# Feed-forward norms in column parts, with the order of flag, products, merges and small loads changed

### What is the reference?

```python
x = x + cross_attention(layernorm(x), ctx, Wq, Wk, Wv, Wo)  # 32 query heads, 8 key heads of 128, rotary, tanh cap 30
h = layernorm(x)
x = x + (silu(h @ (gate_t * gate_s).T) * (h @ (up_t * up_s).T)) @ (down_t * down_s).T    # 512 -> 1792 -> 512, factors -1, 0, 1
x = x + patch_attention(layernorm(x), ctx, key_mask, Wq1, Wk1, Wv1, Wo1)    # 8 heads of 8, 4 patches of 128 columns, exact gelu
h = layernorm(x)
x = x + h @ W.T + bias + sum_e coeffs[e] * scales[e] * (h @ A[e].T) @ Bf[e].T    # 16 experts of rank 16
```

### Which lines change?

- Loads: the low-rank factors and their scales are asked for after tile ("o", 5) instead of after ("q", 6). The key mask and the small constants have a semaphore of their own and are asked for ahead of the gate scales.
- Last attention step: two heads of the previous output projection ahead of the value product, the third behind it, instead of three ahead.
- Norm before the feed-forward: subtraction, transposes, high and low part in two column halves; the first merge's sum is copied out by ScalarE and added to W by GpSimd, where VectorE added it from PSUM.
- Feed-forward: down products in two column halves, each into a bank of its own; the flag's product comes ahead of the last two chunks' down products; the last products are ordered so that the left half ends first. Scaling, sum and statistics after it run by halves.
- Tail: the sum of the second attention is copied out ahead of the last high part of W; column sums are ordered anew.

```diff
@@ sync queue: loads
-                if TILES[n] == ("q", NKV - 2):
+                if TILES[n] == ("o", NKV - 3):
                     sp.wait_ge(tile_used, AT["v", 1] + 1)
                     sp.dma_start(cs[:], io["lora_cs"]).then_inc(cs_in, 16)
...
+            sp.dma_start(qk_const[:], io["qk_const"]).then_inc(key_in, 16)
+            sp.dma_start(key_mask[:], spread(io["key_mask"], D)).then_inc(key_in, 16)
             sp.wait_ge(tile_used, AT["q", NKV - 2] + 1)
             sp.dma_start(gate_s[:, 0:FF], spread(io["gate_s"], FF)).then_inc(gate_s_in, 16)
...
-            sp.dma_start(qk_const[:], io["qk_const"]).then_inc(v1_in, 16)
-            sp.dma_start(key_mask[:], spread(io["key_mask"], D)).then_inc(v1_in, 16)
@@ GpSimd, after the last feed-forward weights are asked for
+            pool.wait_ge(w1_in, 16)
+            pool.wait_ge(merge_out, 1)
+            nc.gpsimd.tensor_tensor(w1[:, 0, :], w1[:, 0, :], o1_cols, ALU.add).then_inc(w_full, 1)
@@ ScalarE, norm before the feed-forward
-            act.wait_ge(x_tr, 2)
-            nc.scalar.activation(xnT_s[0][:], heads_of(t_ps), ACT.Copy).then_inc(x_out, 1)
+            act.wait_ge(rope_add, len(ROPES))
+            act.wait_ge(merge_mm, 1)
+            nc.scalar.activation(o1_cols, merge_ps[0], ACT.Copy).then_inc(merge_out, 1)
+            for n in range(2):
+                act.wait_ge(x_tr, 2 + n)
+                nc.scalar.activation(xnT_s[0][:, 2 * n:2 * n + 2, :], pair_of(xnT_ps[n]), ACT.Copy).then_inc(x_out, 1)
@@ ScalarE, tail
-            merged_hi(3)
             act.wait_ge(o1_mm, 2)
             nc.scalar.activation(o1_cols, o1_ps, ACT.Copy).then_inc(o1_out, 1)
+            merged_hi(3)
@@ VectorE, norms
-                    nc.vector.tensor_scalar(xn[:], rows, mv[:, 0:1], None, ALU.subtract).then_inc(ln_xn, 1)
+                    for side in SIDES:
+                        nc.vector.tensor_scalar(xn[:, side], rows[:, side], mv[:, 0:1], None, ALU.subtract).then_inc(ln_xn, 1)
...
-            second_part_of_rows(2, t_ps)
+            for n in range(2):
+                half = slice(2 * n, 2 * n + 2)
+                dve.wait_ge(x_out, 2 + n)
+                nc.vector.tensor_tensor(xnT_s[1][:, half, :], pair_of(xnT_ps[n]), xnT_s[0][:, half, :].bitcast(F32), ALU.subtract).then_inc(x_lo, 1)
@@ VectorE, feed-forward
                 if c == 1:
-                    merged(0)
+                    seen_keys()
...
-            nc.vector.tensor_copy(flag[:], bank[6][0:1, 0:1]).then_inc(flag_set, 1)
-
-            dve.wait_ge(v1_in, 16 * 5)
-            nc.vector.tensor_scalar(seen[:], key_mask[:], 0.0, None, ALU.is_gt).then_inc(seen_set, 1)
-            dve.wait_ge(seen_set, 1)
-            nc.vector.tensor_scalar(seen[:], seen[:], qk_const[:, 4:5], qk_const[:, 5:6], ALU.mult, ALU.add).then_inc(seen_set, 1)
+            nc.vector.tensor_copy(flag[:], bank[0][0:1, 0:1]).then_inc(flag_set, 1)
...
-            dve.wait_ge(fast.y2_mm, 1)
-            nc.vector.tensor_tensor(ffn_out, y2_ps, down_s[:], ALU.mult).then_inc(y2_scaled, 1)
-            dve.wait_ge(y2_scaled, 1)
-            dve.wait_ge(x_done, 1)
-            nc.vector.tensor_tensor(x, x, ffn_out, ALU.add).then_inc(x_done, 1)
-
-            dve.wait_ge(x_done, 2)
+            for n, side in enumerate(SIDES):
+                dve.wait_ge(fast.y2_mm, n + 1)
+                nc.vector.tensor_tensor(ffn_out[:, side], y2_ps[n], down_s[:, side], ALU.mult).then_inc(y2_scaled, 1)
+                dve.wait_ge(y2_scaled, n + 1)
+                dve.wait_ge(x_done, 1)
+                nc.vector.tensor_tensor(x[:, side], x[:, side], ffn_out[:, side], ALU.add).then_inc(x_done, 1)
+                dve.wait_ge(x_done, n + 2)
+                nc.vector.bn_stats(stats[:, n, :], x[:, side]).then_inc(ln_stat, 1)
@@ TensorE, last attention step
-                    output(g - 1, range(0, G - 1))
+                    output(g - 1, range(0, G - 2))
                 attend(g)
...
+                if g == NKV - 1:
+                    output(g - 1, range(G - 2, G - 1))
                 turn_outputs(g)
@@ TensorE, norm before the feed-forward
             merge(0)
-            transpose_rows(1, t_ps)
-            keep_warm(3)
+            transpose_halves()
+            keep_warm(2)
@@ TensorE, feed-forward
+            def contract_side(c, n, tiles):
+
+                c0, w = CHUNKS[c]
+                pe.wait_ge(w_in["down"][c], 16)
+                if c == 0:
+                    pe.wait_ge(x_done, 1)
+                for t in tiles:
+                    pe.wait_ge(fast.h_lo, c0 // P + t + 1)
+                    for m in range(2):
+                        last = nc.tensor.matmul(y2_ps[n], hT[m][:, c % 2, t, :], part_of("down", c)[:, t * D:(t + 1) * D][:, SIDES[n]],
+                                                start=(c == 0 and t == 0 and m == 0), stop=(c == len(CHUNKS) - 1 and t == tiles[-1] and m == 1))
+                return last
...
-                turn_hidden(ffn, len(CHUNKS) - 1)
-                contract(ffn, len(CHUNKS) - 2)
-                if not ffn.general:
-                    flag_of_all()
-                contract(ffn, len(CHUNKS) - 1)
+                LAST = len(CHUNKS) - 1
+                turn_hidden(ffn, LAST)
...
+                    flag_of_all()
+                    contract_side(LAST - 1, 0, range(KT))
+                    contract_side(LAST - 1, 1, range(KT // 2))
+                    contract_side(LAST, 0, range(KT // 2)).then_inc(ffn.y2_mm, 1)
+                    contract_side(LAST - 1, 1, range(KT // 2, KT))
+                    contract_side(LAST, 1, range(KT // 2)).then_inc(ffn.y2_mm, 1)
@@ TensorE, tail
-                column_sums([(0, 0), (0, 1)])
+                column_sums([(0, 0), (0, 1), (1, 0)])
...
-                column_sums([(0, 2), (1, 0), (1, 1), (1, 2)])
+                column_sums([(0, 2), (1, 1), (1, 2), (0, 3)])
...
-                column_sums([(0, 3), (1, 3)]).then_inc(columns_mm, 1)
+                column_sums([(1, 3)]).then_inc(columns_mm, 1)
```

More of the change, by code:

```diff
@@ L78, in build @@
         allowed, empty, seen_q, keep = sb("allowed", [P, S]), sb("empty", [P, S]), sb("seen_q", [P, S]), sb("keep", [P, 1])
-        stats, mv, mv1, rstd, shift = sb("stats", [P, 6]), sb("mv", [P, 2]), sb("mv1", [P, 2]), sb("rstd", [P, 1]), sb("shift", [P, 1])
+        stats, mv, mv1, rstd, shift = sb("stats", [P, 2, 6]), sb("mv", [P, 2]), sb("mv1", [P, 2]), sb("rstd", [P, 1]), sb("shift", [P, 1])
         xn = sb("xn", [P, D])
@@ L154, in build @@
         q_ps, t_ps, s_ps, o_ps, ot_ps, y_ps, kv_ps = bank[0], bank[1], bank[2], pair, bank[5], bank[6], bank[7]
+        pair_of = lambda b: b.rearrange("p (k s) -> p k s", k=KT // 2)
         heads_of = lambda b: b.rearrange("p (h j) -> p h j", h=G)
-        gate_ps, up_ps, ht_ps, y2_ps = [bank[0], bank[2]], [bank[3], bank[4]], [bank[1], bank[5]], bank[7]
+        SIDES = [slice(0, D // 2), slice(D // 2, D)]
+        gate_ps, up_ps, ht_ps, y2_ps = [bank[0], bank[2]], [bank[3], bank[4]], [bank[1], bank[5]], [bank[7][:, 0:D // 2], bank[6][:, 0:D // 2]]
+        xnT_ps = [bank[1][:, 0:D // 2], bank[2][:, 0:D // 2]]
         merge_ps = [bank[5], bank[0], bank[7], bank[3]]
@@ L164, in build @@
         part_in = [[sem(f"tile{n}_part_in{i}") for i in range(PARTS[n])] for n in range(len(WHOLE))]
-        (early_in, tables_in, ctx_in, small_in, v1_in, gate_s_in, up_s_in, down_s_in, w1_in, cs_in, lora_a_in, lora_b_in, stored) = [
-            sem(n) for n in "early_in tables_in ctx_in small_in v1_in gate_s_in up_s_in down_s_in w1_in cs_in lora_a_in lora_b_in stored".split()]
+        (early_in, tables_in, ctx_in, small_in, key_in, v1_in, gate_s_in, up_s_in, down_s_in, w1_in, cs_in, lora_a_in, lora_b_in, stored) = [
+            sem(n) for n in "early_in tables_in ctx_in small_in key_in v1_in gate_s_in up_s_in down_s_in w1_in cs_in lora_a_in lora_b_in stored".split()]
         piece_in = [sem(f"piece_in{n}") for n in range(2)]
@@ L378, in _ @@
                 nc.gpsimd.memset(v1_cols[:, :, g * HG:(g + 1) * HG, COLS // 2 * g + DH1:COLS // 2 * g + DH1 + 1], 1.0).then_inc(v1_ones, 1)
-            pool.wait_ge(v1_in, 16 * 5)
+            pool.wait_ge(key_in, 16 * 2)
             for p in range(NP):
@@ L395, in _ @@
             pool.wait_ge(v1_mm, 1)
-            pool.wait_ge(ln_xn, 3)
+            pool.wait_ge(ln_xn, 5)
             nc.gpsimd.tensor_copy(gelu1[E1:E1 + 1, :], key_mask[E1:E1 + 1, :]).then_inc(mask_row, 1)
@@ L400, in _ @@
             pool.wait_ge(x_centre_done, 1)
-            pool.wait_ge(merge_out, 1)
+            pool.wait_ge(merge_out, 2)
             pool.wait_ge(w_full, 2)
@@ L547, in merged_hi @@
                 nc.scalar.activation(w1_hi[:, k, :], w1[:, k, :], ACT.Copy).then_inc(w_hi_done, 1)
-            act.wait_ge(fast.y2_mm, 1)
+            act.wait_ge(fast.y2_mm, 2)
             merged_hi(0)
@@ L572, in layer_norm @@
             def layer_norm(n, rows):
-                nc.vector.bn_stats(stats[:], rows).then_inc(ln_stat, 1)
```

(94 more changed lines are left out.)

### What did one profiled run look like?

How to read it: one execution, slowest core, us unless ns; L and a number is a source line. 1 busy time by engine, 2 the same in 40 slices (tenths; PEclk the granted TensorE clock), 3 DMA queues, 4 the chain that set the end, 5 groups by cost and what they waited for, 6 DMA issues and landing times.

```text
span 158.5 us, 2247 instructions; the slowest of 8 cores (156.0 to 158.5 us)
## 1 busy us (share of the span) xinstructions
PE 145.4 (92%) x829; PEld 96.9 (61%) x829; DVE 86.6 (55%) x154; ACT 82.8 (52%) x127; POOL 31.6 (20%) x51
## 2 busy tenths in 40 slices
PE   5679996999999999999999979899999988899991
PEld 5435465785686666657476444588797623774770
DVE  0346567698795383855544121433565766851563
ACT  3130394951817584937672742587994514279110
POOL 2200000004413040210306900810000764000020
PEclk9999999999999999999999999999999999999999
DMA  5999999999999999999999999999162300000002
GB/s 160 245 304 312 347 327 341 345 335 337 325 358 314 316 300 365 334 318 343 356 325 316 300 341 334 308 364 313 48 148 86 127 0 0 4 4 0 0 4 74
DMA packets 8300, 37.56 MB, mean 237 GB/s; under 512 B 1565, under 2 KB 1758, under 8 KB 4830
## 3 DMA queue, kind: packets, MB, share of 16 engines
q1 hardware_dynamic: 6414, 26.10, 50.4%
q0 software_dynamic: 1728, 11.01, 21.8%
q10 hardware_dynamic: 144, 0.26, 0.6%
HBM read 37.11 MB, written 0.26 MB: 236 GB/s over the span
## 4 chain that ended last, share of the span: by engine, by line
PE 48%; DMA 35%; DVE 6%; SPq 4%; issue 3%; POOL 2%; ACT 1%; DVEq 0%
DMA deep<-in_wq 15%; PE bank L854 13%; PE bank L907 11%; DMA down<-in_down 8%; DMA ring<-in_first 7%; DMA key_mask<-in_key_mask 5%; PE bank L877 3%; PE bank L1092 2%; PE pair L890 2%; PE bank L1158 2%; SPq L272 2%; PE bank L898 2%; PE bank L1061 1%; PE bank L869 1%; PE bank L1073 1%
## 5 line engine op out<-in xcount | busy, mean ns | idle before, releaser
L336 POOL TENSOR_TENSOR turned<-rope_a,rope_b 128x512 f32<-128x512 f32 x7 | 9.2, 1309 | 66.3 <-DVE rope_b L618 64.2
L592 DVE TENSOR_TENSOR split_lo<-deep,split_hi 128x1024 fp32r<-128x1024 f32 x10 | 11.8, 1221 | 6.4 <-ACT split_hi L460 6.4
L907 PE MATMUL bank<-deep,oT 128*128 128x512 f32 x32 | 15.0, 593 | 0.0
L907 PE MATMUL bank<-ring,oT 128*128 128x512 f32 x32 | 14.8, 595 | 0.0
L631 DVE TENSOR_TENSOR prob<-prob,allowed 128x512 f32<-128x512 f32 x8 | 5.5, 692 | 16.4 <-ACT prob L431 16.4
L418 ACT ACTIVATE qT<-bank 128x512 f32<-128x512 f32 x8 | 4.8, 595 | 14.2 <-PE bank L869 14.2
L592 DVE TENSOR_TENSOR split_lo<-ring,split_hi 128x1024 fp32r<-128x1024 f32 x8 | 11.5, 1477 | 0.0
L460 ACT ACTIVATE split_hi<-deep 128x1024 fp32r<-128x1024 f32 x10 | 10.0, 1048 | 2.6 <-DMA deep<-in_wq 2.6
L854 PE MATMUL bank<-split_hi,xnT_hi 128*128 128x512 f32 x28 | 10.4, 493 | 0.0
L890 PEld LDWEIGHTS pair<-v_aug,prob 128*128 128x128 f32 x64 | 8.3, 191 | 1.3 <-DVE prob L631 0.7
L907 PEld LDWEIGHTS bank<-ring,oT 128*128 128x128 f32 x32 | 5.7, 190 | 5.5 <-issue 4.8
(11 more groups left out here) (211 smaller groups left out, 317.1 us busy)
## 6 DMA issues: line engine op xcount, KB each, us to landing
deep<-in_wq SPq DMA_DIRECT2D x4, 1024.0 KB, 14.8
ring<-in_wo SPq DMA_DIRECT2D x4, 1024.0 KB, 19.4
deep<-in_wo SPq DMA_DIRECT2D x4, 1024.0 KB, 17.0
ring<-in_wq SPq DMA_DIRECT2D x3, 1024.0 KB, 16.4
gate<-in_gate POOLq DMA_DIRECT2D x3, 1024.0 KB, 12.4
up<-in_up POOLq DMA_DIRECT2D x3, 1024.0 KB, 12.6
down<-in_down POOLq DMA_DIRECT2D x3, 1024.0 KB, 12.2
ring<-in_first SPq DMA_DIRECT2D x4, 512.0 KB, 10.4
```

Source lines behind the costliest of these rows:

```text
L336: nc.gpsimd.tensor_tensor(turned[:], rope_a[:], rope_b[:], ALU.add).then_inc(rope_add, 1)
L592: nc.vector.tensor_tensor(split[1][:, m % 2, half], tile_at(n)[:, half], split[0][:, m % 2, half].bitcast(F32), ALU.subtract).then_inc(spl ...
L907: last = nc.tensor.matmul(y_ps, oT[:, g % 2, h, :], w[:, h, :], start=False, stop=(g == NKV - 1 and h == G - 1))
```

### How fast was the old version?

| | us |
|---|---|
| timed executions | 182.23, 161.24, 183.84 (median 182.23) |
| the profiled execution's own time | 160.29 |
| its span on the slowest core (core 6), other cores 156.0 to 158.1 | 158.5 |
| TensorE busy | 145.4 (92%) |
| VectorE busy | 86.6 (55%) |
| ScalarE busy | 82.8 (52%) |
| GpSimd busy | 31.6 (20%) |

### What did the forecast say?

The prediction took TensorE to bound the kernel from 78 us to the end; 0.6 + 0.4 + 0.6 - 0.15 + 0.2 + 0.1 gave about 1.7 us off 160.8, so 159.1 us, range 157.2 to 161.0.

### What happened to the run time?

Change in run time: +1.8%.

| | before | changed |
|---|---|---|
| timed executions, median (lowest to highest) of 10 | 161.38 (160.56 to 183.84) us | 164.35 (163.12 to 165.06) us |
| ratio of the undisturbed runs, 95% interval | | 1.0179 (1.0133 to 1.0226) |
| the profiled execution's own time | 160.29 us | 164.82 us |
| its spans by core | 156.0 to 158.5 us | 157.2 to 163.0 us |

The kernel became 1.8% slower, by its interval between 1.3 and 2.3%.

The account below looks back on a forecast made before the run.

Parts of the forecast that it names:

- arrive in time by their need on GpSimd: Loads of the low-rank factors and key mask: claimed to land before GpSimd needs them; no cost entered in the sum.
- the 0.2 us for the query tile: Loads: asking for the low-rank factors later brings the last query tile in sooner, a gain of up to 0.2 us.
- head of the output projection behind the value product, last attention step: Last attention step: TensorE's 1.0 us stand for the normalised outputs is partly filled by the moved head, gaining 0.6 us.
- norm in halves: First norm of the feed-forward: half of ScalarE's 0.60 us copy and half the subtraction go before the gate, gaining 0.4 us.
- end of the feed-forward, with TensorE's own queue as the bound: End of the feed-forward: VectorE's chain shortens by 1.5 us, but TensorE's queue before the keys lets only 0.6 us through.
- half-width down products: Down projection of the feed-forward: half-width products cost back some 0.15 us, estimated from the 256-wide gate products.
- reordered tail: Tail of the kernel, where TensorE is full: the new order gains 0.1 us.
- The rival: Factors land after 90 us, GpSimd asks late for feed-forward weights, TensorE waits some 4 us: 164.5 us; slower by over 2%: 0.04.

### Why was the prediction wrong?

**The main cause.** The kernel became slower, 164.35 against 161.38 us, because the key mask and its small constants are now asked for at 71 us, in the stage in which the DMA engines are full, instead of at 115 us, where they are idle half the time. Mask and constants alone made early in the old kernel gave a loss as large (ratio 1.0175); put late again in the changed kernel they left none that is shown (0.9976). The prediction said that factors and mask "arrive in time by their need on GpSimd". They do. The step that failed is that its sum gives the earlier loads no cost: it asked only when the mask arrives, and not what it holds up. The gate scales landed at 95.7 to 106.2 us, by core, where they had landed at 93.5 to 96.4, and the down weight of the last of the four chunks of hidden columns (512 KB) took 13.6 us to land, median of the cores, where it had taken 9.4.

**How 256 KB cost 3.3 us.** That is the 2.0% between the changed kernel (1.0179) and the same with mask and constants late (0.9976); by the two intervals it is 1.2 to 2.9%. By its bytes the mask is worth 0.8 us at the 320 GB/s of that stage (an estimate from the two numbers). But it is one 2 KB row read 128 times. While it was read, from 88 to 92 us, the rate on seven of eight cores fell to between 195 and 249 GB/s at full DMA share, and its packets took 227 ns each. With the same 256 KB read from 128 different rows they took 112 ns, no core fell below 286 GB/s, and the kernel took 1.2% less time.

**How late loads reached TensorE.** Not by weights that TensorE itself missed. ScalarE runs, in order, a check of each weight for large integers between its steps on the hidden rows; a check of a weight that has not landed holds those steps, VectorE's behind them, and TensorE's products last. Before, ScalarE stood there 1.0 us at most and TensorE paused 0.3 us at most; now it stood 1.4 to 3.8 us and TensorE paused 0.5 to 4.9 us. On five cores VectorE also started 3.2 to 6.2 us late on the hidden rows, as the scales had not landed. This fits cores 6 and 7, which paused 4.9 and 3.9 us though ScalarE stood at unlanded weights only 1.5 and 1.6 us: it had begun late and had its checks still to do. How much of the loss each of the two ways made is open. With the five late checks left out, the mask still early and the weights nearly as late (12.3 us), the profiled execution took 159.52 us and TensorE did not pause there. That run takes the work of the checks away together with the waiting in them.

**The clock added to the loss.** The prediction held no term for it. Core 0 in the changed kernel, busy times of the engines in stretches of 2 us (stretch, length, then TensorE's products, its weight loads, VectorE, ScalarE, GpSimd; the last three columns are the granted clock, the DMA engines' share and GB/s):

```profile
113.00:115.00 2.00, 0.66 (x4) 0.42 (x4) 1.60 (x3) 0.21 (x1) 2.00 (x3) 1.00 0.60 231
115.00:117.00 2.00, 0.00 (x0) 0.00 (x0) 0.00 (x0) 2.00 (x7) 0.60 (x2) 0.90 0.11 45
117.00:119.00 2.00, 1.50 (x7) 1.53 (x8) 1.78 (x5) 2.00 (x3) 0.00 (x0) 0.50 0.02 8
119.00:121.00 2.00, 2.00 (x11) 2.00 (x11) 1.24 (x3) 2.00 (x6) 0.00 (x0) 0.50 0.67 205
...
123.00:125.00 2.00, 2.00 (x17) 2.00 (x17) 0.73 (x2) 0.76 (x3) 0.00 (x0) 0.89 0.60 226
```

TensorE did nothing from 115 to 117 us, then worked at 0.50, that is 1.2 in place of 2.4 GHz, for some 6 us. From the first gate product to the value products, core 0 took 28.68 us. Without pauses it is 21.3 us (five cores before: 21.24 to 21.29; five with the late checks left out: 21.34 or 21.35). The pauses are 4.2 us of the difference, and 28.68 - 21.34 - 4.2 = 3.1 us is left for the clock. Core 4 paused 3.9 us and took 28.56 us, so 3.3 us are left. Core 1 paused 2.4 us and kept a clock of 1.000: it took 24.14 us, so even there 0.4 us are left that the list of waits does not show, and as much of the 3.1 and 3.3 us need not be the clock. The length of the pause does not settle it alone: core 2 paused 2.1 us, less than core 1, and worked at about half clock for some 3 us behind it; it took 25.21 us, so 1.8 us are left. By the Trainium skill, TensorE: Matmul & The Clock Gate, section "What's actually happening", the throttled state is the default and activity releases it; the rows agree, in that the fall comes behind the empty stretch and full work brings the clock back.

**The gains, term by term.** The engines' part of the change was nearly of the forecast size: with both moves of loads undone the kernel took 0.9% less than before, 1.4 us, where about 1.5 us was forecast for these terms (all but the 0.2 us for the query tile).

| term | forecast | measured |
|---|---|---|
| head of the output projection behind the value product, last attention step | 0.6 us | from the last scores to the last output transposes 5.33 before, 5.09 us after: 0.24 us. The wait fell from 1.0 to 0.4 us, but the value product took 1.17 in place of 0.91 us. The term was too large |
| norm in halves | 0.4 us | from the statistics to the first gate product 3.19 before, 2.79 us after: 0.4 us |
| end of the feed-forward, with TensorE's own queue as the bound | 0.6 us | from the value products to the keys 5.21 before on the slowest core, 4.32 us after: 0.9 us, but 0.2 to 0.4 us on the others (4.57 to 4.67 before), where the mask had landed sooner. With mask and constants early in the old kernel it is 4.60 to 4.62 us on all cores, so the halves are worth 0.3 us |
| half-width down products | -0.15 us | 21.27 against 21.34 us for the stage on cores without pauses: -0.1 us |
| reordered tail | 0.1 us | from the first product with the centred rows to the store 10.63 before, 10.30 us with loads undone: 0.3 us |
| later factors bring the last query tile sooner | 0.2 us | not a gain; with the mask late, 0.9976 with later factors and 0.9912 without, but the intervals overlap |

**The rival had the time, by luck.** The prediction named one way to slower, a wait for late feed-forward weights, and priced it at 164.5 us, near the 164.35 measured; to all outcomes slower by over 2% it gave a chance of 0.04. It put the cause on the factors and the way on GpSimd. Both were elsewhere: with the factors' loads alone put back the kernel was as slow (1.0198). The page before showed DMA engines busy at 90% or more in every slice up to 111 us, and its trace ScalarE already waiting 0.2 to 1.0 us for weights in its checks on four cores. Taken together that was a path with about 1 us of slack, and the load added in front of it was the strongest effect of the change.

### What carries over to other kernels?

A load moved earlier is free only where the DMA engines have room; ask for each one what lands later because of it and who waits for that, above all an engine that does side work on the data in program order ahead of its main work. Where the engines are full, a row spread over all partitions by repeated reading can cost more than its bytes, as the 2 KB row did here (227 in place of 112 ns a packet). And a pause of TensorE is to be priced with the slow clock that may follow: here some 3 us more behind pauses of about 4 us, 1.8 us more behind one of 2.1 us, and none behind one of 2.4 us.

### What did the runs show of the hardware?

- One 2 KB row of HBM read 128 times in a full stage: in the four kernels that do it at 71 us, 21 of 32 core records show 193 to 253 GB/s in 88 to 92 us; in the four that do not, none of 32 is below 284. The row's packets took 196 to 227 ns by kernel (means of eight cores), 112 ns from different rows. The gate scales, a 7 KB row read 128 times, were loaded in the same stage in all eight kernels, and in the four without the early 2 KB row the mean of 84 to 100 us stayed at 311 to 326 GB/s. Why some cores are spared and why the longer row does no such harm is open.
- The key mask's comparison on VectorE, 128x512 from and to on-chip memory, took 0.49 us on core 0 of the changed kernel, where GpSimd was scaling tiles of 128x128 next to it, and 2.15 us on core 5 of the kernel without late checks, where GpSimd was adding and filling. There:

```profile
109.16 1.30 POOL L377 TENSOR_TENSOR ring<-ring,rope_a 128x512 f32<-128x512 f32 x1 [7.44 <-DMA ring<-in_w]
...
109.76 2.15 DVE L613 TENSOR_SCALAR seen<-key_mask 128x512 f32<-128x512 f32 x1
...
110.68 0.95 POOL L381 MEMSET ring<- 128x1024 f32 x1
```

  By the Trainium skill, SBUF — State Buffer, section "SBUF: two separate sides", VectorE and GpSimd share one pair of ports as an exclusive lock for some of their operations; the rows agree in so far as VectorE's operation ends at 111.9 us, after GpSimd's second listed operation (111.6 us), and the core 0 comparison shows that not every operation of GpSimd does it. It cost nothing here: on that core TensorE's only long wait from 100 to 125 us was for a load.
